# Attention mask of a GNN + MoE kernel: two AND instructions per slot become one

## The chip, the cores and the metric

One NeuronCore of a Trainium2 chip runs the whole program. The metric is the device time in microseconds (us) of one execution of the kernel. The five engines that matter here are TensorE (PE, with PEld for its weight loads), VectorE (DVE), ScalarE (ACT), GpSimd (POOL) and SyncE (SP, which only issues DMAs here). Each engine works off its own instruction list in order; they meet only through semaphores.

## What is computed

The reference is one layer: a graph attention with 16 heads over 2048 nodes, then a feed-forward part with routed experts. Only the first half is touched by the change:

```python
x = x + gnn(layernorm(x), adj, W_seq, a1, a2, W_out, b_out)
x = x + ffn(layernorm(x)[None], gate, corr_bias, w1, w2, fc1_w, fc2_w, up_w, down_w)[0]

def gnn(x, adj, W_seq, a1, a2, W_out, b_out):      # N = 2048, H = 16, DH = 32
    seq = (x @ W_seq).reshape(N, H, DH)
    score1 = einsum('nhd,d->hn', seq, a1)
    score2 = einsum('nhd,d->hn', seq, a2)
    scores = leaky_relu(score1[:, :, None] + score2[:, None, :], 0.2)
    scores = scores + (1.0 - adj)[None, :, :] * -65500.0
    attn = softmax(scores, axis=-1)
    hidden = einsum('hij,jhd->ihd', attn, seq).reshape(N, D_IN)
    return elu(hidden @ W_out + b_out)
```

The kernel uses that exp(leaky_relu(s1 + s2)) is one of two products exp(s1)·exp(s2), by the sign of s1 + s2. So per head it needs a matrix of flags "s1[i] + s2[j] > 0", ANDed with the adjacency, and multiplies values by flags in place of a softmax matrix.

## The kernel before, in words

**Units and slots.** The attention is cut into 32 units: 8 pairs of heads (`p`, `PAIRS = H // 2`), and in each pair four units `k` = 0 to 3: the head is `2p + k % 2`, the half of the 2048 target nodes is `k // 2`. The text writes a unit as (p,k). A unit's flags lie in slot `k` of a buffer with four slots: 16 rows `j` (each 128 source nodes on the partitions) by 1024 target nodes, one byte each. Seen as 32-bit words (`mw`), a row has 256 words.

**Who does what for one unit.**
- `compare`: VectorE makes rows 0 to 5 (`DVE_J = 6`) with six instructions (line 828), ScalarE rows 6 to 15 with ten (line 757).
- Mask: VectorE ANDs the flags with the adjacency `adjw`. `mask_own` (line 836) does VectorE's own six rows, 1536 words per partition, right behind the compare that made them, and waits for that compare's semaphore `dve_compared`. `mask_acts` (line 843) does ScalarE's ten rows, 2560 words, one unit later, and then counts `m_ready` up.
- TensorE multiplies (lines 1010 and 1014): for each of 8 tiles of target nodes 16 matmuls with the flags as weights and 16 with the adjacency. It waits for `m_ready`, for `sums_ready` of the unit two before (PSUM is double buffered), and at the start of each head for `lo_ready`.
- `collect` (line 850): VectorE sums the PSUM result into SBUF with three instructions.
- `combine` (lines 953, 953, 958): GpSimd scales and adds the sums. It is let go by `dve_compared`, that is by the end of a VectorE compare. In every second unit `products` (lines 943, 945) follows: GpSimd makes the next head's values, ScalarE rounds them to 16 bits (line 765), VectorE makes the low part (`low_values`, line 857) and so counts `lo_ready`.

**Order on VectorE.** It is written out by hand. In the loop body, for each k: wait for TensorE's unit (p,k), `collect(p,k)`, for k of 2 and 3 `low_values(p+1, k%2)`, then `compare(p+1,k)`, `mask_own(p+1,k)`, and `mask_acts` of the unit before. The first pair has its own order ahead of the loop (lines 908 to 929): there VectorE also patches the adjacency for nodes with no neighbour (`apply_empty_rows`, lines 448 and 450). After the last pair TensorE transposes and projects (lines 684 and 695), for which GpSimd normalises (line 669).

Of the kernel before, what the change touches and what calls it, by code (L numbers as in the profile page):

```python
# [30 lines left out]
ALU = mybir.AluOpType  # L31
# [13 lines left out]
IC = 1024  # L45
# [5 lines left out]
DVE_J = 6  # L51
# [16 lines left out]
def build(nc, x, adjT, w_seqT, a_cols, a_mask, w_out, b_out, gateT, corr, w1T, w2T, fc1T, fc2T, upT, downT,  # L68
# [6 lines left out]
    with ctx:  # L75
        def sem(name):
            return ctx.enter_context(nc.semaphore(name))
# [15 lines left out]
        def at(off, words, dt=f32):  # L93
            v = arena[:, off - O_ARENA:off - O_ARENA + words]
            return v if dt == f32 else v.bitcast(dt)
# [5 lines left out]
        adjw = at(O_ADJ, 8192, u32).rearrange("p (j i) -> p j i", j=T)  # L101
# [14 lines left out]
        mw = at(O_M, 16384, u32).rearrange("p (b j i) -> p b j i", b=MB, j=T)  # L116
# [581 lines left out]

        PAIRS = H // 2
        prod_ready, hi_copied, lo_ready = sem("prod_ready"), sem("hi_copied"), sem("lo_ready")  # L700
        dve_compared, act_compared, own_masked = sem("dve_compared"), sem("act_compared"), sem("own_masked")
        m_ready, unit_in_psum, sums_ready, sums_free = sem("m_ready"), sem("unit_in_psum"), sem("sums_ready"), sem("sums_free")
        act_passed = sem("act_passed")
        bias_copied, scaled_step = sem("bias_copied"), sem("scaled_step")
# [4 lines left out]
        with nc.Block() as block:  # L709
# [112 lines left out]
            def _(dve):  # L822
# [7 lines left out]
                    last.then_inc(dve_compared, 1)  # L830


                def mask_own(p, k):
                    cols = slice((k // 2) * IC // 4, (k // 2 + 1) * IC // 4)
                    dve.wait_ge(dve_compared, 4 * p + k + 1)
                    nc.vector.tensor_tensor(mw[:, k, 0:DVE_J, :], mw[:, k, 0:DVE_J, :], adjw[:, 0:DVE_J, cols],  # L836
                                            ALU.bitwise_and).then_inc(own_masked, 1)

                def mask_acts(p, k):
                    cols = slice((k // 2) * IC // 4, (k // 2 + 1) * IC // 4)  # L840
                    dve.wait_ge(act_compared, 4 * p + k + 1)
                    dve.wait_ge(own_masked, 4 * p + k + 1)
                    nc.vector.tensor_tensor(mw[:, k, DVE_J:, :], mw[:, k, DVE_J:, :], adjw[:, DVE_J:, cols],  # L843
                                            ALU.bitwise_and).then_inc(m_ready, 1)

                def collect(p, k):

# [25 lines left out]
                def split_low():  # L873

                    dve.wait_ge(wo_high, 1)
                    nc.vector.tensor_tensor(wo_parts[:, 1, :, :], wo_sb, wo_parts[:, 0, :, :].bitcast(f32), ALU.subtract)
                    steps[0] += 1
                    nc.vector.memset(bout_parts.bitcast(f32), 0.0).then_inc(dve_step, 1)
                    dve.wait_ge(dve_step, steps[0])
                    nc.vector.tensor_copy(bout_parts[0:1, :], bout_high[0:1, :].bitcast(f32))  # L880
                    nc.vector.tensor_tensor(bout_parts[BLOW:BLOW + 1, :], bout_sb[BLOW:BLOW + 1, :],
                                            bout_high[BLOW:BLOW + 1, :].bitcast(f32), ALU.subtract)
                    nc.vector.tensor_scalar(ones_r, ident2, 0.0, 1.0, ALU.mult, ALU.add).then_inc(wo_low, 1)

                def body(p, last=False, first=False):
                    for k in range(4):
                        if last and k == 2:
                            dve.wait_ge(sums_free, UNITS)
                            nc.vector.reciprocal(rden[:, 0:IT, :], hid[:, 0:IT, :, DH]).then_inc(rden_ready, 1)
                            split_low()  # L890
                        if last and k == 3:
                            low_of_h(dve, 0)
                            low_of_h(dve, 1)
                        if k or not first:
                            dve.wait_ge(unit_in_psum, 4 * p + k + 1)
                            collect(p, k)
                        if not last:
                            if k >= 2:
                                low_values(p + 1, k % 2)
                            compare(p + 1, k)  # L900
                            mask_own(p + 1, k)

                        if k == 0:
                            mask_acts(p, 3)
                        elif not last:
                            mask_acts(p + 1, k - 1)

                dve.sem_inc(sums_ready, 2)
                dve.wait_ge(seq_in_psum, 8)
                compare(0, 0)  # L910
                mask_own(0, 0)
                compare(0, 1)
                mask_own(0, 1)
                mask_acts(0, 0)
                low_first(0, slice(0, T_A))
                products_first(slice(T_A, T))
                low_first(1, slice(T_A, T))
                compare(0, 2)
                mask_acts(0, 1)
                apply_empty_rows((2,))  # L920
                low_values(0, 1)
                apply_empty_rows((3,))
                mask_own(0, 2)
                dve.wait_ge(unit_in_psum, 1)
                collect(0, 0)
                mask_acts(0, 2)
                compare(0, 3)
                mask_own(0, 3)
                body(0, first=True)
                with dve.Fori(1, PAIRS - 1) as p:  # L930
                    body(p)
# [1066 lines left out]
```

## Time and profile before

| | us |
|---|---|
| median of 3 runs | 1020.65 (1020.57 to 1023.06) |
| the profiled execution | 1021.08 |
| its span, first to last instruction | 1019.3 |
| attention units on TensorE, in the trace | 83.7 to about 465.5 |
| granted TensorE clock, mean | 0.998 |

The profiled execution lies 0.43 us above the median of the runs. The page lists busy time per engine and divides the span into 40 slices; the attention fills slices 4 to 18. In them PE, VectorE and ScalarE all show eights and nines, so the page alone can't say which of the three sets the pace. The groups of rows below are taken from closer views of that stretch.

### The profile page before, as it was taken

Reading aid. Unit: us, or ns where it says so; the run is one execution under the profiler, and the core shown is the slowest. Engines: PE = TensorE matmul, PEld = TensorE weight load, DVE = VectorE, ACT = ScalarE, POOL = GpSimd, SP = SyncE. Lnnn points to the kernel's source line nnn. Section 1 sums busy time; section 2 is a strip of 40 time slices with the busy share of each in tenths; the row PEclk is TensorE's granted clock in tenths of the full one; section 3 lists DMA queues with packets and bytes.
Section 4 is the critical chain, followed back from the end, with each engine's and each line's share of the span. In section 5 each row is a group of like instructions: output and inputs, shape, how many; then the busy total and the mean of one; then the engine's idle time right before and its main releaser. Section 6 shows DMA issues by size and latency. Waiting matters only on the chain.

```text
span 1019.3 us, 27487 instructions
## 1 busy us (share of the span) xinstructions
PE 987.3 (97%) x11399; PEld 889.2 (87%) x11399; DVE 765.0 (75%) x1097; ACT 662.4 (65%) x995; POOL 359.6 (35%) x312
## 2 busy tenths in 40 slices
PE   7998999999999999999999999999999999999998
PEld 6877999999999999998777888888888889988887
DVE  6799999999999999974997343458765566546554
ACT  3479999999999999814775343344355456655431
POOL 3112466676767766753531000000264000016400
PEclk9999999999999999999999999999999999999999
DMA  9931111111111111712764000020163134462332
GB/s 246 106 71 42 64 45 44 62 47 44 44 44 61 47 44 44 242 55 88 251 229 144 1 1 1 10 74 1 42 217 114 42 104 130 128 198 84 93 129 99
DMA packets 53601, 90.02 MB, mean 88 GB/s; under 512 B 5904, under 2 KB 30096, under 8 KB 52976
## 3 DMA queue, kind: packets, MB, share of 16 engines
q1 hardware_dynamic: 43104, 67.26, 19.8%
q0 software_dynamic: 7296, 12.59, 6.9%
q10 hardware_dynamic: 3088, 8.49, 2.6%
q8 instruction: 92, 1.51, 0.6%
q14 instruction: 21, 0.17, 0.0%
HBM read 74.82 MB, written 26.08 MB: 99 GB/s over the span
## 4 chain that ended last, share of the span: by engine, by line
PE 44%; DVE 5%; DMA 4%; issue 1%; ACT 1%; SPq 0%; POOL 0%; DVEq 0%; ACTq 0%
PE bank L1836 17%; PE bank L1369 17%; PE bank L1913 2%; DMA xr<-in_x 2%; DMA xs<-sorted_latent_rows 2%; PE bank L1866 1%; DVE hid L1164 1%; DVE hid L1161 1%; PE bank L1821 1%; PE bank L1819 1%; PE bank L1857 1%; PE bank L1863 1%; DVE stat L1166 1%; PE bank L1864 1%; PE bank L1867 1%
## 5 line engine op out<-in xcount | busy, mean ns | idle before, releaser
L757 ACT ACTIVATE arena<-arena 128x1024 fp8e4<-128x1024 f32 x320 | 336.9, 1135 | 2.6 <-ACT arena L749 1.6
L1010 PE MATMUL bank<-arena 128*128 128x132 f16 x4096 | 283.6, 220 | 9.2 <-DVE arena L857 6.6
L1010 PEld LDWEIGHTS bank<-arena 128*128 128x128 fp8e4 x4096 | 244.3, 97 | 11.0 <-DVE arena L857 7.8
L1369 PE MATMUL bank<-xt,up_parts 128*128 128x512 f32 x768 | 186.2, 391 | 1.9 <-DVE up_parts L1353 1.9
L953 POOL TENSOR_TENSOR arena<-arena 128x264 f32<-128x264 f32 x64 | 150.8, 2376 | 104.1 <-DVE arena L828 83.6
L1836 PE MATMUL bank<-down_parts,h_parts 128*128 128x512 f32 x768 | 184.4, 389 | 0.0
L1014 PE MATMUL bank<-arena 128*128 128x66 f16 x4096 | 172.3, 195 | 0.0
L1836 PEld LDWEIGHTS bank<-down_parts,h_parts 128*128 128x128 f32 x768 | 144.0, 188 | 29.9
L1369 PEld LDWEIGHTS bank<-xt,up_parts 128*128 128x128 f32 x768 | 142.2, 188 | 30.5 <-issue 2.1
L828 DVE TENSOR_SCALAR arena<-arena 128x1024 uint8<-128x1024 f32 x192 | 156.7, 882 | 0.0
L1014 PEld LDWEIGHTS bank<-arena 128*128 128x128 fp8e4 x4096 | 153.5, 98 | 0.0
L1343 DVE TENSOR_TENSOR relu_sb<-relu_sb 128x512 f32<-128x512 f32 x64 | 44.3, 692 | 122.3 <-ACT relu_sb L1318 114.9
L1318 ACT ACTIVATE relu_sb<-bank 128x512 f32<-128x512 f32 x64 | 38.2, 597 | 144.6 <-PE bank L1369 139.8
L1790 POOL DMA_INDIRECT sorted_latent_rows<-latent,slot_idx x32 | 35.0, 1093 | 210.0 <-DVE slot_idx L1660 192.2
L843 DVE TENSOR_TENSOR arena<-arena 128x2560 uint32<-128x2560 uint32 x32 | 102.2, 3194 | 0.0
L1337 ACT CAST down_parts<-down_sb 128x512 fp32r<-128x512 f32 x64 | 39.9, 623 | 71.4 <-PE bank L1836 65.8
L1802 POOL DMA_INDIRECT y_gathered<-sorted_expert_rows,slot_idx x32 | 32.5, 1017 | 149.1 <-DMA sorted_expert_rows<-expert_y 128.2
L1358 DVE TENSOR_TENSOR down_parts<-down_sb,down_parts 128x512 fp32r<-128x512 f32 x64 | 44.2, 691 | 49.6 <-ACT down_parts L1337 46.8
L943 POOL TENSOR_TENSOR arena<-arena 128x512 f32 (+2 forms) x32 | 49.2, 1539 | 68.8 <-ACT arena L231 29.0
L836 DVE TENSOR_TENSOR arena<-arena 128x1536 uint32<-128x1536 uint32 x32 | 56.3, 1759 | 1.1
L850 DVE TENSOR_REDUCE arena<-bank 128x198 f32<-128x396 f32 (+1 forms) x96 | 44.0, 510 | 10.1 <-PE bank L1010 10.1
L695 PE MATMUL bank<-wo_parts,hT 128*128 128x512 f32 x192 | 46.6, 391 | 0.0
(250 smaller groups left out, 1383.7 us busy)
## 6 DMA issues: line engine op xcount, KB each, us to landing
arena<-s_rows SPq DMA_DIRECT2D x32, 512.0 KB, 3.5
sorted_latent_rows<-zeros SPq DMA_DIRECT2D x1, 4992.0 KB, 18.6
xs<-sorted_latent_rows SPq DMA_DIRECT2D x39, 128.0 KB, 2.2
sorted_expert_rows<-expert_y SPq DMA_DIRECT2D x39, 128.0 KB, 1.7
arena<-in_adjT POOLq DMA_DIRECT2D x8, 512.0 KB, 27.6
xr<-in_x SPq DMA_DIRECT2D x16, 256.0 KB, 4.0
x_rows<-hid SPq DMA_DIRECT2D x16, 256.0 KB, 3.6
up_sb<-in_upT ACTq DMA_DIRECT2D x4, 1024.0 KB, 6.9
```

The source lines that it names most:

```text
L695: last = nc.tensor.matmul(bank[2 + t % 2][:, :], hT[:, t % 2, a, k, :], wo_parts[:, b, k, :], start=False, stop=(n == len(terms) - 1))
L757: last = nc.scalar.activation(m8[:, k, j, :], s1b[:, k % 2, :], ACT.Sigmoid, bias=bias_now[:, k % 2, j:j + 1], scale=STEEP, saturate=False)
L828: last = nc.vector.tensor_scalar(mu8[:, k, j, :], s1b[:, k % 2, :], neg_s2[:, 2 * p + k % 2, j:j + 1], float(ONE8), ALU.is_gt, ALU.mult)
L836: nc.vector.tensor_tensor(mw[:, k, 0:DVE_J, :], mw[:, k, 0:DVE_J, :], adjw[:, 0:DVE_J, cols], ALU.bitwise_and).then_inc(own_masked, 1)
L843: nc.vector.tensor_tensor(mw[:, k, DVE_J:, :], mw[:, k, DVE_J:, :], adjw[:, DVE_J:, cols], ALU.bitwise_and).then_inc(m_ready, 1)
L943: nc.gpsimd.tensor_tensor(vtmp[:, tiles, c * W1:c * W1 + DH], vh[:, tiles, :], val[:, tiles, bass.ds(h, 1)].to_broadcast([P, n, DH]), ALU. ...
L953: last = nc.gpsimd.tensor_tensor(scaled[:, k % 2, :, c * W1:(c + 1) * W1], sums[:, k % 2, :, c * W1:(c + 1) * W1], coef[:, h, tiles, c:c + ...
L1010: last = nc.tensor.matmul(o, m8[:, k, j, i * P:(i + 1) * P], vs[:, b, j, :], start=(j == 0), stop=(j == T - 1))
L1014: nc.tensor.matmul(od, adj8[:, ja, (k // 2) * IC + i * P:(k // 2) * IC + (i + 1) * P], vs[:, b, ja, :].rearrange("p (s c) -> p s c", s=2)[ ...
L1343: nc.vector.tensor_tensor(r, r, r, ALU.mult).then_inc(sq_ready, 1)
L1369: last = nc.tensor.matmul(bank[6 + s % 2][:, :], sa[:, s % 2, a, k, :], xt[c][:, b, k, :], start=(i == 0), stop=(i == len(mm) - 1))
L1836: last = nc.tensor.matmul(ob[t][:, :], hhl[:, s % 2, a, t * P:(t + 1) * P], sb_[:, s % 2, b, :], start=(n == 0 and (a, b) == TERMS[0]), st ...
```

## The change

One function `mask(p, k)` takes the place of `mask_own` and `mask_acts`. It waits for ScalarE's and VectorE's compares of the unit and ANDs all sixteen rows, 4096 words, in one instruction. It stands where `mask_acts` stood: one unit behind the compare. The semaphore `own_masked` goes. Calls of `mask_own` go without replacement, also in the order of the first pair.

```diff
-                def mask_own(p, k):
-                    cols = slice((k // 2) * IC // 4, (k // 2 + 1) * IC // 4)
-                    dve.wait_ge(dve_compared, 4 * p + k + 1)
-                    nc.vector.tensor_tensor(mw[:, k, 0:DVE_J, :], mw[:, k, 0:DVE_J, :], adjw[:, 0:DVE_J, cols],
-                                            ALU.bitwise_and).then_inc(own_masked, 1)
-
-                def mask_acts(p, k):
+                def mask(p, k):
                     cols = slice((k // 2) * IC // 4, (k // 2 + 1) * IC // 4)
                     dve.wait_ge(act_compared, 4 * p + k + 1)
-                    dve.wait_ge(own_masked, 4 * p + k + 1)
-                    nc.vector.tensor_tensor(mw[:, k, DVE_J:, :], mw[:, k, DVE_J:, :], adjw[:, DVE_J:, cols],
-                                            ALU.bitwise_and).then_inc(m_ready, 1)
+                    dve.wait_ge(dve_compared, 4 * p + k + 1)
+                    nc.vector.tensor_tensor(mw[:, k, :, :], mw[:, k, :, :], adjw[:, :, cols], ALU.bitwise_and).then_inc(m_ready, 1)
...
                             compare(p + 1, k)
-                            mask_own(p + 1, k)
                         if k == 0:
-                            mask_acts(p, 3)
+                            mask(p, 3)
                         elif not last:
-                            mask_acts(p + 1, k - 1)
+                            mask(p + 1, k - 1)
...
                 compare(0, 0)
-                mask_own(0, 0)
                 compare(0, 1)
-                mask_own(0, 1)
-                mask_acts(0, 0)
+                mask(0, 0)
                 low_first(0, slice(0, T_A))
                 products_first(slice(T_A, T))
                 low_first(1, slice(T_A, T))
                 compare(0, 2)
-                mask_acts(0, 1)
+                mask(0, 1)
                 apply_empty_rows((2,))
                 low_values(0, 1)
                 apply_empty_rows((3,))
-                mask_own(0, 2)
                 dve.wait_ge(unit_in_psum, 1)
                 collect(0, 0)
-                mask_acts(0, 2)
+                mask(0, 2)
                 compare(0, 3)
-                mask_own(0, 3)
                 body(0, first=True)
```

## Rows read from the trace of the kernel before

**Rows 1.** The page, part 1: busy us (share of the span) xinstructions.
```profile
PE 987.3 (97%) x11399; PEld 889.2 (87%) x11399; DVE 765.0 (75%) x1097; ACT 662.4 (65%) x995; POOL 359.6 (35%) x312
```

**Rows 2.** Busy time by windows, one window for each period of four units.
```profile
core 0: us, PE busy (x) PEld busy (x) DVE busy (x) ACT busy (x) POOL busy (x), PEclk, DMA share, GB/s
...
228.73:275.33 46.60, 46.27 (x1031) 46.09 (x1028) 46.46 (x48) 46.08 (x47) 31.81 (x21) 1.00 0.13 48
275.33:321.93 46.60, 46.26 (x1030) 46.08 (x1027) 46.46 (x48) 44.06 (x45) 31.81 (x21) 1.00 0.13 48
```

**Rows 3.** Waits of PE, 75 to 480 us: us in total, times, longest.
```profile
PE bank L1010 <- DVE arena L857: 6.6, 7, 3.6
```

**Rows 4.** Timeline of PE: start us, us, engine line op, tiles, shape, count, [idle before].
```profile
99.02 0.29 PE L1010 MATMUL bank<-arena 128*128 128x132 f16 x1 [3.62 <-DVE arena L857]
...
125.42 0.23 PE L1010 MATMUL bank<-arena 128*128 128x132 f16 x1 [1.80 <-DVE arena L850]
...
149.88 0.23 PE L1010 MATMUL bank<-arena 128*128 128x132 f16 x1 [1.25 <-DVE arena L857]
...
250.83 1.09 PE L1010 MATMUL bank<-arena 128*128 128x132 f16 x16
...
252.27 1.10 PE L1010 MATMUL bank<-arena 128*128 128x132 f16 x16
...
289.65 0.23 PE L1010 MATMUL bank<-arena 128*128 128x132 f16 x1 [0.34 <-DVE arena L857]
```

**Rows 5.** Timeline of DVE: one unit of the loop and the next one's start.
```profile
253.17 5.69 DVE L828 TENSOR_SCALAR arena<-arena 128x1024 uint8<-128x1024 f32 x6
258.90 1.76 DVE L836 TENSOR_TENSOR arena<-arena 128x1536 uint32<-128x1536 uint32 x1
260.57 3.27 DVE L843 TENSOR_TENSOR arena<-arena 128x2560 uint32<-128x2560 uint32 x1
263.76 1.37 DVE L850 TENSOR_REDUCE arena<-bank 128x198 f32<-128x396 f32 x3
265.06 4.05 DVE L828 TENSOR_SCALAR arena<-arena 128x1024 uint8<-128x1024 f32 x6
```

**Rows 6.** Timeline of DVE near the end of the attention, with GpSimd at rest.
```profile
434.56 1.76 DVE L836 TENSOR_TENSOR arena<-arena 128x1536 uint32<-128x1536 uint32 x1
436.24 2.82 DVE L843 TENSOR_TENSOR arena<-arena 128x2560 uint32<-128x2560 uint32 x1
438.97 1.38 DVE L850 TENSOR_REDUCE arena<-bank 128x198 f32<-128x396 f32 x3
```

**Rows 7.** Timeline of DVE in the first pair of heads.
```profile
86.31 5.70 DVE L828 TENSOR_SCALAR arena<-arena 128x1024 uint8<-128x1024 f32 x6
91.93 2.81 DVE L843 TENSOR_TENSOR arena<-arena 128x2560 uint32<-128x2560 uint32 x1
...
148.58 1.24 DVE L857 TENSOR_TENSOR arena<-arena 128x1056 f16<-128x1056 f32 x1
```

**Rows 8.** Timeline in narrow windows and of POOL: GpSimd's combine.
```profile
259.15 2.00 POOL L953 TENSOR_TENSOR arena<-arena 128x264 f32<-128x264 f32 x1 [1.54 <-DVE arena L828]
...
261.12 3.21 POOL L953 TENSOR_TENSOR arena<-arena 128x264 f32<-128x264 f32 x1
...
264.52 0.65 POOL L958 TENSOR_TENSOR hid<-arena 128x264 f32 x1 [0.18 <-POOL arena L953]
...
444.86 1.24 POOL L953 TENSOR_TENSOR arena<-arena 128x264 f32<-128x264 f32 x2
```

**Rows 9.** Timeline of DVE in a narrow window: one compare beside a combine instruction.
```profile
429.30 1.13 DVE L828 TENSOR_SCALAR arena<-arena 128x1024 uint8<-128x1024 f32 x1
```

**Rows 10.** Busy time by windows: one microsecond early in unit (0,1), columns as in rows 2.
```profile
101.00:102.00 1.00, 1.00 (x13) 1.00 (x12) 0.97 (x2) 1.00 (x2) 0.00 (x0) 0.50 0.00 0
```

**Rows 11.** Timeline of POOL and of PE behind unit (7,1): normalise, then transposes.
```profile
447.89 4.15 POOL L669 TENSOR_TENSOR hn<-hid,rden 128x512 f32<-128x512 f32 x2 [1.07 <-DVE rden L889]
...
452.94 1.04 PE L684 MATMUL bank<-ident,hn 128*128 128x128 f32 x8
```

More of the change, by code:

```diff
@@ L700, in build @@
         prod_ready, hi_copied, lo_ready = sem("prod_ready"), sem("hi_copied"), sem("lo_ready")
-        dve_compared, act_compared, own_masked = sem("dve_compared"), sem("act_compared"), sem("own_masked")
+        dve_compared, act_compared = sem("dve_compared"), sem("act_compared")
         m_ready, unit_in_psum, sums_ready, sums_free = sem("m_ready"), sem("unit_in_psum"), sem("sums_ready"), sem("sums_free")
```

## The prediction, made before the changed kernel was run

> **What bounds the kernel now.** I started with the page's busy shares: PE 97% of the span, VectorE 75%, ScalarE 65% [rows 1]. These are averages over stages with different limits, and the change lies in one stage, the attention. So the second view was the busy time in windows of one period (four units, one pair of heads). A period lasts 46.60 us. VectorE is busy for 46.46 of it and PE for 46.27; ScalarE is busy for 46.08 in one and 44.06 in the next [rows 2]. All three look full. What tells them apart is who waits for whom. PE waits for VectorE's line 857 seven times, 6.6 us in all, the longest 3.6 [rows 3]; in the timeline of PE this is one short stop each period, as at 289.65 us with 0.34 us idle ahead of it [rows 4]. The timeline of VectorE shows no idle time at all: each instruction starts as the one before it ends [rows 5]. So in the loop VectorE sets the pace and PE stops once each period for it.
>
> How much faster could PE go by itself? A tile's 32 matmuls repeat after 252.27 - 250.83 = 1.44 us [rows 4]; 8 tiles make a unit of 11.52 us, four units 46.08 us. VectorE's period is 46.60. So PE is only 0.52 us per period behind its own limit, and **0.52 us per period is all that any relief of VectorE can bring in the loop**.
>
> **What the change removes from VectorE, per unit.**
>
> First, one instruction's fixed cost. Without GpSimd beside them the two masks take 438.97 - 434.56 = 4.41 us from start to start [rows 6]. One mask of 4096 words: the durations 1.76 us for 1536 words and 2.82 for 2560 give (2.82 - 1.76) / 1024 = 1.035 ns a word, so 2.82 + 1536 × 1.035 ns = 4.41 us as a duration; the next instruction starts 0.09 before a mask's end (436.24 + 2.82 - 438.97), so 4.32 from start to start. Saved: **0.09 us**.
>
> Second, a wait that drains the engine. `mask_own` waits for the compare directly in front of it. It starts 0.04 us after that compare's end (253.17 + 5.69 = 258.86 against 258.90) [rows 5]. In the first pair there is one place where the mask behind a compare doesn't depend on it: line 843 at 91.93 us starts 0.08 us before the compare's end (86.31 + 5.70 = 92.01) [rows 7]. The new mask always stands in this second position, since it waits for the compare of the unit before, long done. Saved: 0.04 + 0.08 = **0.12 us**.
>
> The Trainium skill, page "VectorE: DVE Perf Modes", section "The DRAIN you can't avoid", speaks against this second saving: chaining VectorE instructions without semaphores is said to gain nothing, as "the semaphore costs nothing extra here". By that page the 0.12 would be 0. The two kinds of place in this trace differ by 0.12 us, so here I take the trace; the page's result is a rival below.
>
> Third, GpSimd's share. VectorE's mask is 0.45 us longer beside a combine: 3.27 us in the loop against 2.82 with GpSimd at rest [rows 5, 6]. The timeline of GpSimd shows how. The first line 953 starts at 259.15, 0.25 us into line 836, and ends at 261.15, 0.49 after line 836 does; the second starts at 261.12 and ends at 264.33, again 0.49 after line 843's end at 263.84. Alone two such instructions take 1.24 us [rows 5, 8]. So GpSimd's instruction waits while a VectorE mask runs, slips in at the boundary, and the VectorE instruction then starting pays 0.45. With one mask there is no boundary inside it. Counted from the mask's end, the first line 953 then ends at +0.49, the second at +1.11, and line 958 starts at +1.29 (after the gap of 0.18 of [rows 8]); VectorE's collect runs from -0.08 to +1.29. Collect doesn't pay for GpSimd: 1.37 us with it at work, 1.38 without [rows 5, 6]. Line 958 now meets the next compare (or line 857), whose price is 1.13 - 0.74 = 0.39 us; 0.74 is the undisturbed compare, since six in 4.05 us leave 0.66 from start to start and the 0.08 overlap [rows 5, 9]. So one hold of 0.45 goes and one of 0.39 comes. What lies on the ends: if line 958 slips into collect, 0.45 is saved; if it costs 0.17 more than the old one (its whole 0.65 less an overlap), a loss of 0.17; if one more instruction is paid for, a loss of 0.4. I take it as even, which the 0.39 row is nearest to.
>
> Sum per unit 0.09 + 0.12 = 0.21, per period 0.84: **VectorE's period becomes 45.76 us, below PE's 46.08**. PE becomes the bound, its stop at line 857 disappears, and of the 0.84 only 0.52 is cashed.
>
> ScalarE is next. In the later of the two windows its 45 instructions fill 44.06 us, 2.0 less than PE's limit; in the earlier one it runs 47 instructions in 46.08 us, so it is catching up on a backlog [rows 2]. It doesn't bind. The new mask wants ScalarE's rows 1.8 us earlier than line 843 did (it starts where line 836 stood), and in the first pair that is tightest: but VectorE never stood idle for them, and by the timeline the closest call that matters, `mask(0,1)` at 91.9 us, comes after ScalarE's rows as line 843 did at 91.93 [rows 7]. GpSimd's combine ends at about the mask's end + 1.94 in place of + 1.33, 0.6 us later; it is busy 31.8 of 46.6 us [rows 2], which covers that. In a unit where line 857 comes first, products wait for that line and not for combine.
>
> **What it moves in the first pair.** `mask_own(0,1)` used to run before VectorE's waits for ScalarE; its six rows are now done inside `mask(0,1)`, after compare(0,2) at 86.31. So `low_values(0,1)` ends later by 4.32 - 2.73 = 1.6 us, and PE, which stopped for it until 99.02 [rows 4], starts unit (0,1) at 100.6. Price 1.6 us on PE. But PE stops again before unit (0,3), 1.80 us until 125.42, for collect(0,1) [rows 4]. Up to that collect VectorE has as many masks in both kernels (three whole ones against three of each part), so it comes at 123.4 instead of 124.0: PE can start (0,3) at max(124.9, 125.4 - 1.80 + 1.6 = 125.2) = 125.2. The 1.6 us is swallowed. If PE lost, say, another 3 us here to its clock (3 us into unit (0,1) the granted clock still reads 0.50, the level of 1.2 GHz [rows 10], behind a stop of 3.6 us that now becomes 5.2), the start would be 128.2, and 2.5 us more than the next stop hides.
>
> The next stop is unit (1,1), which begins at 149.88 after 1.25 us of waiting for line 857 at 148.58 [rows 4, 7]. Up to there VectorE saves 5 × 0.09 + 4 × 0.12 + the 0.06 of three holds = 1.1 us, so line 857 ends at 148.7 and PE starts at 148.8; PE alone could at 125.2 + 23.04 = 148.3. **Gain at this point 1.1 us.**
>
> **From there to the end.** Unit (7,1) starts six periods later: before at 149.88 + 6 × 46.60 = 429.5, now at 148.8 + 6 × 46.08 = 425.3. The gain is 1.1 + 6 × 0.52 = **4.2 us**. After it PE runs (7,1), (7,2), the transposes and (7,3). The transposes at 452.94 need GpSimd's normalise, which ends at 447.89 + 4.15 = 452.04 [rows 11]: 0.9 us of slack. That chain starts with collect(7,1), where VectorE is as early as PE or earlier, so the slack stays. The output stage behind it follows in chains that start from the last unit, so it moves as a whole and keeps the 4.2.
>
> The profiled execution of 1021.08 us would come to 1016.9. It lies 0.43 above the median of 1020.65, so for a median I forecast 1016.5.
>
> **The rivals.**
>
> (a) The drain costs nothing, as the skill's page has it: VectorE's period is 46.60 - 4 × 0.09 = 46.24. VectorE still binds. The gain is 6 × 0.36 plus 5 × 0.09 = 2.6 us, time 1018.0. Against it speaks the place at 91.93 us. Chance 0.11.
>
> (b) GpSimd's line 958 costs 0.17 us more per unit than what it replaces: period 45.76 + 0.68 = 46.44, gain 6 × 0.16 + 0.6 = 1.6, time 1019.1. For it: line 958 would be issued within 0.1 us of the next compare, a near tie. Against it: 0.39 us was the price where the two met. Chance 0.12.
>
> (c) Slower. The three combine instructions now queue up behind one long mask and come out in a row. If VectorE pays for one more of them in each unit (0.42, the mean of 0.39 and 0.45), its period is 45.76 + 1.68 = 47.44, and the kernel loses 6 × 0.84 + 0.2 = 5.2 us: 1025.9. The point from which it decides is 0.21 us per unit, half of one such hold. Against it: collect is not longer beside GpSimd. The Trainium skill, page "GPSIMD Engine Reference", lists contention with VectorE instructions in a two-port mode or with two SBUF inputs, and collect is neither; the row of 1.37 us agrees. Chance 0.08.
>
> (d) The gain arises and is lost behind the attention, or at the start by a longer stretch at PE's low clock (it needs over 0.5 us extra to cost anything, 4.7 to cost all): no change, 1020.5. For it: the stages behind have waits for DMAs of their own. Against: these are issued after the attention's end. Chance 0.05.
>
> (e) Something unnamed, 0.04, spread evenly to both sides.
>
> **How the numbers follow.** The forecast has 0.60. Its own range is 1015.4 to 1017.6: 0.5 for collect paying off at the start or the output stage landing otherwise, 1.1 if the first pair brings nothing. With (a) and (b) it reaches up to 1019.6, 0.83 in all; I set 1015.2 to 1020.3 to take in the mixtures of (b) and (d). A measurement of this kernel can tell about 0.3%, 3.1 us. Faster by more than that: the forecast and half of (e), 0.62. Within it: (a), (b), (d), 0.28. Slower by more: (c) and half of (e), 0.10.
>
> **What would show it.** In the changed kernel's trace: one mask instruction of 4.4 us in place of 1.76 and 3.27, and starting 0.08 before the compare's end. If it is 4.85, the 0.45 is still paid inside it. PE's waits for line 857 gone after unit (1,1), and periods of 46.08 on PE. A VectorE with idle time ahead of collect, or none but earlier and earlier against PE. Line 953 starting once and ending 0.49 after the mask; the first or second compare behind collect lengthened by 0.39. Unit (0,1) starting at 100.6, unit (0,3) at 125.2. Wrong would be a period above 46.2 (a, b), or above 46.6 (c); then the lengths of collect, compare and line 857 in the loop say who pays.

## The result, and the profile after

The changed kernel takes 1018.73 us (median; 1015.78 to 1023.39) against 1021.69 for the kernel before, measured beside it. The ratio is 0.9975, 95% interval 0.9963 to 0.9986: 2.6 us less, with 1.4 and 3.8 as the ends. That is the forecast's direction, but the forecast was 4.2 us less, which lies outside the interval. In time, 1018.73 stands against 1016.5; 1.0 us of the difference is that the kernel before itself came out at 1021.69 here and not at 1020.65. The time lies inside the full range, 1015.2 to 1020.3, but above the forecast's own part of it, which ended at 1017.6: the range reaches so high only for rivals (a), (b) and (d). The trace below shows that (a) and (b) did not take place; a part of (d) did, a loss at the start, but from another cause than the one it named. That the time fell into the range is luck to that extent. By the bound of 0.3% (3.1 us) it is "no difference" rather than "faster". The profiled execution took 1018.40 us, its span 1016.6.

First the loop, since nearly all steps were about it. The timeline of VectorE of the changed kernel (start us, us, engine, line, operation, tiles, shapes, count, [idle before, who ended it]), one unit and the next compare; it answers to [rows 5]:

```profile
250.05 6.09 DVE L828 TENSOR_SCALAR arena<-arena 128x1024 uint8<-128x1024 f32 x6
256.06 4.41 DVE L837 TENSOR_TENSOR arena<-arena 128x4096 uint32<-128x4096 uint32 x1
260.39 1.38 DVE L843 TENSOR_REDUCE arena<-bank 128x198 f32<-128x396 f32 x3
261.69 4.45 DVE L828 TENSOR_SCALAR arena<-arena 128x1024 uint8<-128x1024 f32 x6
```

One mask of 4.41 us, as worked out. It starts 0.08 us before the compare's end (250.05 + 6.09 = 256.14), so the drain is gone. The mask holds no GpSimd time any more, collect doesn't either, and the compare behind it is 0.40 us longer (4.45 against 4.05 in [rows 5]). These are the three places where the forecast had them. Six periods of VectorE, from line 850 of unit (1,1) to that of (7,1), last 421.35 - 147.64 = 273.7 us, 45.62 each, against 46.59 before; the forecast was 45.76.

The waits of PE, 75 to 480 us (who waited for whom: us in total, times, longest), which answer to [rows 3]:

```profile
PE bank L998 <- DVE arena L850: 6.3, 2, 5.7
PE bank L684 <- PEq L709: 1.6, 1, 1.6
PE bank L998 <- issue: 0.2, 1, 0.2
```

Line 850 of the changed kernel is `low_values`, line 857 before. Two stops for it where there were seven: 5.7 us ahead of unit (0,1), 0.5 ahead of (1,1), none after it. Busy time by windows, one period of 46.08 us, answers to [rows 2]; PE is busy to the last digit:

```profile
core 0: us, PE busy (x) PEld busy (x) DVE busy (x) ACT busy (x) POOL busy (x), PEclk, DMA share, GB/s
226.00:272.08 46.08, 46.08 (x1027) 46.08 (x1025) 46.08 (x44) 45.74 (x46) 35.21 (x21) 1.00 0.14 48
```

PE's starts of units (0,1) and (1,1), which answer to [rows 4]:

```profile
100.63 0.29 PE L998 MATMUL bank<-arena 128*128 128x132 f16 x1 [5.72 <-DVE arena L850]
...
148.94 0.23 PE L998 MATMUL bank<-arena 128*128 128x132 f16 x1 [0.54 <-DVE arena L850]
```

Forecast were 100.6 and 148.8. In between, unit (0,3) starts at 125.21 without a stop, forecast 125.2. From compare(0,2), at 86.31 before and 86.32 after, the last collect comes at 465.53 before and at 461.66 after: 3.87 us earlier.

**So the loop did what was forecast, and still 1.3 us or more are missing.** The place where they go doesn't appear in any stretch that the prediction looked at. It is ahead of compare(0,2), where VectorE's first mask now meets GpSimd's first products. In the kernel before these are four instructions of normal length. They start inside VectorE's second run of compares, which takes 5.26 us for them where the first, without them, takes 4.06:

```profile
67.01 4.06 DVE L828 TENSOR_SCALAR arena<-arena 128x1024 uint8<-128x1024 f32 x6
...
72.78 5.26 DVE L828 TENSOR_SCALAR arena<-arena 128x1024 uint8<-128x1024 f32 x6
...
73.48 1.43 POOL L943 TENSOR_TENSOR arena<-arena 128x384 f32<-128x384 f32 x1 [28.96 <-ACT arena L231]
74.86 0.66 POOL L945 COPY arena<-arena 128x12 f32<-128x12 f32 x1
75.48 1.34 POOL L943 TENSOR_TENSOR arena<-arena 128x384 f32<-128x384 f32 x1
76.78 0.67 POOL L945 COPY arena<-arena 128x12 f32<-128x12 f32 x1
```

In the changed kernel, the same four, and VectorE's compares and mask and ScalarE's rounding beside them:

```profile
72.62 1.49 POOL L931 TENSOR_TENSOR arena<-arena 128x384 f32<-128x384 f32 x1 [29.76 <-ACT arena L231]
74.06 0.21 POOL L933 COPY arena<-arena 128x12 f32<-128x12 f32 x1
74.23 0.86 POOL L931 TENSOR_TENSOR arena<-arena 128x384 f32<-128x384 f32 x1
75.03 4.40 POOL L933 COPY arena<-arena 128x12 f32<-128x12 f32 x1
...
65.36 8.04 DVE L828 TENSOR_SCALAR arena<-arena 128x1024 uint8<-128x1024 f32 x12
74.58 4.79 DVE L837 TENSOR_TENSOR arena<-arena 128x4096 uint32<-128x4096 uint32 x1 [1.19 <-ACT arena L757]
...
79.47 0.86 ACT L769 CAST arena<-arena 128x792 f16<-128x792 f32 x1 [1.45 <-POOL arena L933]
...
84.63 0.29 DVE L861 TENSOR_TENSOR arena<-arena 128x128 f32<-128x128 f32 x1 [3.29 <-ACT arena L231]
```

A copy of twelve words takes 4.40 us, because VectorE's mask of 4.79 us lies over it: it ends at 79.43, the mask at 79.37. ScalarE waits 1.45 us for it, and behind that wait in its queue stand its last copies of the values (line 231). For these VectorE waits with its own share of the first products (line 861, 3.29 us of idle time against 1.16 before), and compare(0,2) comes behind those. A second thing differs: the twelve compares now run without a mask between them, at their undisturbed 8.04 us, and GpSimd's first instruction, started within them, ends only 0.71 us after their end at 73.40. The single executions differ in where the mask lands on the four instructions, so the price isn't the same each time.

### The profile page after: what moved, and what is told of

It reads as the page before. It is cut to its first block, busy times and chain, and to the rows that moved or that the text cites. A ratio compares the mean times of both kernels' runs of the same rounds, so it can differ in the third digit from the quotient of the medians.

```text
span 1016.6 us, 27448 instructions
## 1 busy us (share of the span) xinstructions
PE 986.0 (97%) x11399; PEld 889.2 (87%) x11399; DVE 757.0 (74%) x1065; ACT 662.5 (65%) x995; POOL 386.0 (38%) x312
## 3 DMA queue, kind: packets, MB, share of 16 engines
q8 instruction: 92, 1.51, 0.6%
## 4 chain that ended last, share of the span: by engine, by line
PE 44%; DVE 5%; DMA 3%; issue 1%; ACT 1%; SPq 0%; POOL 0%; DVEq 0%; ACTq 0%
PE bank L1824 17%; PE bank L1357 17%; PE bank L1901 2%; DMA xr<-in_x 2%; PE bank L1854 1%; DVE hid L1152 1%; DMA xs<-sorted_latent_rows 1%; DVE hid L1149 1%; DVE stat L1154 1%; PE bank L1809 1%; PE bank L1845 1%; PE bank L1851 1%; PE bank L1807 1%; PE bank L1852 1%; PE bank L1855 1%
## 5 line engine op out<-in xcount | busy, mean ns | idle before, releaser
L941 POOL TENSOR_TENSOR arena<-arena 128x264 f32<-128x264 f32 x64 | 147.6, 2326 | 83.5 <-DVE arena L828 62.8
L828 DVE TENSOR_SCALAR arena<-arena 128x1024 uint8<-128x1024 f32 x192 | 165.5, 930 | 0.0
L837 DVE TENSOR_TENSOR arena<-arena 128x4096 uint32<-128x4096 uint32 x32 | 141.6, 4424 | 1.2 <-ACT arena L757 1.2
L1331 DVE TENSOR_TENSOR relu_sb<-relu_sb 128x512 f32<-128x512 f32 x64 | 44.3, 692 | 123.4 <-ACT relu_sb L1306 123.2
L931 POOL TENSOR_TENSOR arena<-arena 128x512 f32 (+2 forms) x32 | 55.8, 1742 | 61.1 <-ACT arena L231 29.8
L695 PE MATMUL bank<-wo_parts,hT 128*128 128x512 f32 x192 | 46.6, 392 | 0.0
L1341 DVE TENSOR_TENSOR up_parts<-up_sb,up_parts 128x512 fp32r<-128x512 f32 x64 | 43.7, 685 | 1.9 <-ACT up_parts L1318 1.9
```

Source lines behind the costliest of these rows:

```text
L695: last = nc.tensor.matmul(bank[2 + t % 2][:, :], hT[:, t % 2, a, k, :], wo_parts[:, b, k, :], start=False, stop=(n == len(terms) - 1))
L828: last = nc.vector.tensor_scalar(mu8[:, k, j, :], s1b[:, k % 2, :], neg_s2[:, 2 * p + k % 2, j:j + 1], float(ONE8), ALU.is_gt, ALU.mult)
L837: nc.vector.tensor_tensor(mw[:, k, :, :], mw[:, k, :, :], adjw[:, :, cols], ALU.bitwise_and).then_inc(m_ready, 1)
L931: nc.gpsimd.tensor_tensor(vtmp[:, tiles, c * W1:c * W1 + DH], vh[:, tiles, :], val[:, tiles, bass.ds(h, 1)].to_broadcast([P, n, DH]), ALU. ...
L941: last = nc.gpsimd.tensor_tensor(scaled[:, k % 2, :, c * W1:(c + 1) * W1], sums[:, k % 2, :, c * W1:(c + 1) * W1], coef[:, h, tiles, c:c + ...
L1331: nc.vector.tensor_tensor(r, r, r, ALU.mult).then_inc(sq_ready, 1)
```

## The experiments

All medians and ratios are against the kernel before, run beside each. Three stretches of each trace carry the argument. *Input*: from ScalarE's copy of token tile 9 (line 231) to that of tile 15; from tile 8, as some expectations have it, it is 2.65 us more. *Attention*: from compare(0,2) to the last collect. *Rest*: from there to the end of the span. All in us, each from one profiled execution. The stretch ahead of tile 9 is not in the table; it moves by itself, from 66.5 to 69.0 us. In the cuts of code of this section waits and definitions are left out, and the comments are added.

| kernel | input | attention | period of VectorE | rest |
|---|---|---|---|---|
| before | 16.56 | 379.22 | 46.59 | 553.8 |
| before again (e6) | 16.60 | 379.58 | 46.59 | 554.3 |
| changed | 17.43 | 375.34 | 45.62 | 554.9 |
| changed again (e1) | 18.51 | 375.41 | 45.62 | 553.3 |
| changed, third (e10) | 18.50 | 375.65 | 45.62 | 557.7 |
| first mask split (e5) | 16.59 | 375.43 | 45.62 | 554.1 |
| the same again (e9) | 16.53 | 375.93 | 45.62 | 552.8 |
| only first mask merged (e8) | 17.94 | 379.49 | 46.59 | 552.2 |
| changed, first pair anew (e3) | 18.50 | 375.41 | 45.62 | 552.6 |
| changed, short masks (e4) | 17.79 | 374.64 | waits | 555.3 |
| changed, memset 180 words (e7) | 17.22 | 376.86 | 46.23 | 553.1 |
| changed, memset 512 words (e12) | 18.47 | 377.24 | 46.29 | 551.5 |
| two masks, placed late (e2) | 16.56 | 376.72 | 45.99 | 555.1 |
| the same again (e11) | 18.41 | 376.82 | 45.99 | 552.9 |

The last column moves by up to 6.2 us between executions, by 4.4 between two of the same kernel (e1, e10), with no order by kernel: its mean is 554.1 over the seven traces of the changed kernel and its variants e3, e4, e7 and e12, and 554.0 over the two of the kernel before. Its scatter was not followed further. Attention, period and input are steady or move for a reason.

**e1, e10: the changed kernel again.** No edit.

> The changed kernel once more, with a profile of another execution. Theory A (the gain arises in the attention, and what is missing to it behind the attention is chance of this one execution: late landings of the xr loads and one fall of TensorE's clock): collect of unit (7,3) starts again at 461.7 us (465.5 in the kernel before), but the first matmul of line 1357 can lie anywhere within 1 to 2 us of 539.7, and the time is 3.9 us below the kernel before within the scatter. Theory B (a part of the gain is lost behind the attention each time): the same 461.7, the first matmul of line 1357 again not before 539.7, and the time 2.5 us below the kernel before.

> The changed kernel for the third time. Theory C: a copy of 12 words of 4.4 us on GpSimd again, 20 to 21.2 us from the copy of tile 8 to that of tile 15, mean 2.4 us below the kernel before.

e1: median 1019.25, ratio 0.9981 (0.9965 to 0.9996); e10: 1020.27, 0.9985 (0.9975 to 0.9995). Neither theory of e1 had it right. The collect that both put at 461.7 came at 464.18. The attention took the same 375.4; it started later. This is what led to the input stage: GpSimd's copy took 4.39 us again and ScalarE waited 2.54. That was theory C, and e10's trace agrees with it (18.50 for 16.6). Its time does not reach what was expected: the mean of its runs is 0.9 us below that of the kernel before beside it (standard error 0.5), not 2.4.

```profile
76.52 4.39 POOL L933 COPY arena<-arena 128x12 f32<-128x12 f32 x1
80.87 0.86 POOL L931 TENSOR_TENSOR arena<-arena 128x384 f32<-128x384 f32 x1
81.68 0.20 POOL L933 COPY arena<-arena 128x12 f32<-128x12 f32 x1
...
81.91 0.85 ACT L769 CAST arena<-arena 128x792 f16<-128x792 f32 x1 [2.54 <-POOL arena L933]
```

**e2, e11: the new order without the merging.**

```diff
-  nc.vector.tensor_tensor(mw[:, k, :, :], ...).then_inc(m_ready, 1)
+  nc.vector.tensor_tensor(mw[:, k, 0:DVE_J, :], ...).then_inc(own_masked, 1)
+  nc.vector.tensor_tensor(mw[:, k, DVE_J:, :], ...).then_inc(m_ready, 1)
...
   pe.wait_ge(m_ready, 4 * p + k + 1)
+  pe.wait_ge(own_masked, 4 * p + k + 1)
```

> The masks stay two instructions as before, but both stand where the one mask of the changed kernel stands, behind the compare of the next unit. This keeps the saved wait and undoes the merging. Theory A (wait and fixed cost are separate savings; GpSimd slips in at the boundary of the two masks): VectorE's period is 45.62 + 4 x (0.08 for the second start + 0.45 for the hold at the boundary - 0.40 for the hold in compare) = 46.14 us, TensorE stops for about 0.06 us a period, time as the changed kernel or up to 0.5 us above. Rival (the wait costs nothing, the merging brought all): VectorE's period stays near 46.5, time within 1 us of the kernel before.

> The kernel of e2 once more. Its first mask lets GpSimd in at its boundary (19.2 us between the copies of tiles 8 and 15), and its attention took 1.3 us longer from compare(0,2) on than with merged masks. Theory C: a mean within 0.7 us of the changed kernel, above that of e9. If its lower mean of e2 (1017.2) comes back, something else speeds it up, and the traces have to say what.

e2: median 1016.58, ratio 0.9954 (0.9939 to 0.9969); e11: 1019.00, 0.9963 (0.9950 to 0.9976). The period is 45.99 in both (forecast 46.14): of the change's 0.97 us per period the order alone brings 0.60; the merging adds 0.37. Neither is the wait or the fixed cost alone, because GpSimd's holds move too. Two units of e2's loop:

```profile
250.76 6.09 DVE L828 TENSOR_SCALAR arena<-arena 128x1024 uint8<-128x1024 f32 x6
256.77 1.75 DVE L837 TENSOR_TENSOR arena<-arena 128x1536 uint32<-128x1536 uint32 x1
258.44 3.26 DVE L839 TENSOR_TENSOR arena<-arena 128x2560 uint32<-128x2560 uint32 x1
261.62 1.38 DVE L846 TENSOR_REDUCE arena<-bank 128x198 f32<-128x396 f32 x3
262.91 4.05 DVE L828 TENSOR_SCALAR arena<-arena 128x1024 uint8<-128x1024 f32 x6
266.89 1.75 DVE L837 TENSOR_TENSOR arena<-arena 128x1536 uint32<-128x1536 uint32 x1
268.56 2.81 DVE L839 TENSOR_TENSOR arena<-arena 128x2560 uint32<-128x2560 uint32 x1
```

The own mask starts 0.08 us before the compare's end in place of 0.04 after it: 0.12 a unit, 0.48 a period. The other 0.1 comes from the holds: the kernel before pays 0.45 us in the second mask of all four units, e2 pays 0.45 there in two (3.26 against 2.81) and 0.40 in two compares (6.09 against the 5.69 of [rows 5]). In the same way the merging's 0.37 is about 0.3 of fixed cost and 0.07 of holds. The rival, a wait that costs nothing, is out. The first mask in two parts is no sure cure: in e2 GpSimd slipped in at the boundary and ScalarE didn't wait; in e11 both parts caught it, the input took 18.41 us and ScalarE waited 2.41.

```profile
77.64 1.73 POOL L936 COPY arena<-arena 128x12 f32<-128x12 f32 x1
79.33 3.43 POOL L934 TENSOR_TENSOR arena<-arena 128x384 f32<-128x384 f32 x1
```

e2's profiled execution took 1019.73, the slowest of its runs, so its low median isn't explained by its trace; the repeat came out higher, with a mean of 1018.7 against 1017.2, but that is still 1.9 us below e10 beside it, and not within 0.7 of the changed kernel as expected. Over both sets of runs the mean is 1017.9 (0.4), 1.6 (0.5) below the changed kernel, although the attention takes 1.3 us longer and the input stage is as long in one of the two traces. What speeds this kernel up is not shown.

**e3: a new order for the first pair.** Rows 0 to 5 of unit (0,1) are masked in VectorE's idle time, and its low values go ahead of the patches.

```diff
   low_first(0, slice(0, T_A))
+  mask_first(slice(0, DVE_J), own_masked)      # unit (0,1)
...
-  mask(0, 1)
-  apply_empty_rows((2,))
-  low_values(0, 1)
-  apply_empty_rows((3,))
+  mask_first(slice(DVE_J, T), m_ready)         # unit (0,1)
+  low_values(0, 1)
+  apply_empty_rows((2, 3))
```

> The changed kernel, with the first pair of heads ordered anew: VectorE's six rows of unit (0,1) are masked ahead of products_first, where VectorE stands idle for ScalarE in the changed kernel (3.3 us), and low_values(0,1) goes ahead of both patches of the adjacency. Theory A: TensorE starts unit (0,1) at about 95 us in place of 100.6, its clock doesn't fall, and the next thing it meets is VectorE again: collect(0,1) or line 850 ahead of (1,1), both 1.7 us earlier than in the changed kernel. Unit (1,1) starts at 147.3 to 148.4 in place of 148.9, all later ones by as much earlier: 0.5 to 1.6 us below the changed kernel. Rival (the 5.7 us stop is a real loss on the path): 5 us below it.

Median 1019.88, ratio 0.9988 (0.9974 to 1.0001): nothing gained on the changed kernel. PE's stop ahead of (0,1) shrank from 5.7 to 1.1 us, but the time came back at units (0,3), (1,0) and (1,1), and the last collect is 375.41 us behind compare(0,2), as in e1. Both cases were wrong on what comes next. It is ScalarE:

```profile
133.83 1.38 DVE L847 TENSOR_REDUCE arena<-bank 128x198 f32<-128x396 f32 x3
137.71 1.26 DVE L854 TENSOR_TENSOR arena<-arena 128x1056 f16<-128x1056 f32 x1 [2.50 <-ACT arena L765]
...
139.03 0.23 PE L1005 MATMUL bank<-arena 128*128 128x132 f16 x1 [3.55 <-DVE arena L854]
```

VectorE waits 2.50 us for ScalarE's rounding (line 765), which stands behind 40 compares that ScalarE ran with gaps of 0.2 us at most. In all kernels with the merged mask and full masks line 850 of (1,1) comes 61.3 us after compare(0,2), whatever the order ahead of it. The changed kernel's own trace shows the same wait one unit earlier:

```profile
135.22 1.26 DVE L850 TENSOR_TENSOR arena<-arena 128x1056 f16<-128x1056 f32 x1 [0.91 <-ACT arena L765]
```

So the first 1.1 us of the forecast gain was bounded by ScalarE, at 0.95.

**e4: less VectorE work.** Rows 8 to 15 stay unmasked, so this kernel leaves out a part of the work.

```diff
-                            mask(p + 1, k - 1)
+                            mask(p + 1, k - 1, slice(0, 8))      # rows 0 to 7 only
```

> The changed kernel, but from unit (0,3) on the mask covers rows 0 to 7 only, 2048 words in place of 4096; rows 8 to 15 stay unmasked, so part of the computation is left out. VectorE gets 2.1 us back in each unit, 8.5 a period. Theory A (TensorE is the bound at 46.08 us a period): VectorE gets idle time, the time stays within 1 us of the changed kernel, the last collect at 461 to 461.7. Rival (VectorE's work still sets the pace somewhere in the loop): several us below it.

Median 1018.12, ratio 0.9972 (0.9956 to 0.9988). With 8.5 us a period taken from VectorE the attention takes 374.64 us, 0.8 less than in the changed kernel. All of that arises ahead of unit (1,1), which TensorE starts 0.9 us earlier; from there to unit (6,1) five periods take 46.08 us each in both. VectorE now waits, between 150 and 430 us 34.3 for TensorE and 20.7 for ScalarE:

```profile
DVE arena L843 <- PE bank L998: 34.3, 13, 4.0
DVE arena L850 <- ACT arena L765: 20.7, 8, 6.8
```

TensorE is the bound once VectorE's period is under 46.08 us, as the forecast had it.

**e7, e12: more VectorE work,** a memset behind each mask of pairs 1 to 6, of 180 and of 512 words.

```diff
                             mask(p + 1, k - 1)
+                        if not (first or last):
+                            dve.wait_ge(ballast_done, 4 * p + k - 3)
+                            nc.vector.memset(ballast, 0.0).then_inc(ballast_done, 1)
```

> The changed kernel with a memset of 180 words of a dead region behind each mask of pairs 1 to 6: some 0.25 us more on VectorE per unit, 1.0 us per period. Theory A (VectorE's period counts only against TensorE's 46.08): the period becomes 45.62 + 1.0 = 46.6 us, TensorE stops at line 850 again for about 0.5 us a period, time 2.5 to 3 us above the changed kernel, near the kernel before. Rival (TensorE or ScalarE bound with room, VectorE's length no matter): no change against the changed kernel.

> As e7, with 512 words: 0.13 us for 180 words becomes 0.13 + 332 x 1.04 ns = 0.48 us a unit, 1.9 us a period. Theory A: VectorE's period is 47.5 us, TensorE stops 1.4 us in each of six periods, time 7 to 8.5 us above the changed kernel. Rival (VectorE's length no matter): no change.

e7: median 1020.89, ratio 0.9996 (0.9984 to 1.0007); e12: 1021.08, 0.9988 (0.9973 to 1.0004). The sizes were off. VectorE's period rose to 46.23 and 46.29, not to 46.6 and 47.5, and the attention from 375.4 to 376.9 and 377.2. TensorE's own starts show it too: from unit (1,1) to (6,1) a period takes 46.31 and 46.32 us, in the changed kernel 46.08. That is 1.2 us in five periods, and 0.3 and 0.5 more come in the sixth, against 1.5 and 1.8 measured. So VectorE's length does count from 46.08 on; the rival is out. The times are too coarse for this: the mean of the runs is 1.4 (0.6) and 0.6 (0.7) above the changed kernel. Why did 512 words cost hardly more than 180? The timeline of VectorE in e12:

```profile
248.75 4.41 DVE L839 TENSOR_TENSOR arena<-arena 128x4096 uint32<-128x4096 uint32 x1
253.22 0.48 DVE L903 MEMSET score_columns<- 128x512 f32 x1
253.62 1.31 DVE L845 TENSOR_REDUCE arena<-bank 128x198 f32<-128x396 f32 x3
...
266.65 4.09 DVE L830 TENSOR_SCALAR arena<-arena 128x1024 uint8<-128x1024 f32 x6
```

From mask to compare the unit is 0.48 us longer than in the changed kernel, the 0.48 that were expected. But the six compares are back at 4.09 us from 4.45: GpSimd finishes nearly all of its three instructions during memset and collect, and the last one reaches only 0.2 us into the compare. So the 0.40 us really is the price of line 958 (946 in the changed kernel) running into a compare, and time in which VectorE leaves GpSimd alone removes it. In e7 a memset costs 0.13 us a unit, not the 0.25 of the expectation.

**e5, e9: the first mask as before, all others merged.**

```diff
   compare(0, 0)
+  mask_first(slice(0, DVE_J), own_masked)      # unit (0,0)
   compare(0, 1)
-  mask(0, 0)
+  mask_first(slice(DVE_J, T), m_ready)         # unit (0,0)
```

> The changed kernel, but the mask of the very first unit (0,0) stays in two instructions as in the kernel before, the first of them between the two first compares; all other masks stay merged. Theory C (formed from the traces of the first four runs: the one long mask of unit (0,0) keeps GpSimd from finishing its first products; a copy of 12 words takes 4.4 us there; ScalarE's rounding on line 769 waits for it and the end of the input stage comes 0.9 to 2.0 us later): no ScalarE wait for GpSimd ahead of line 769, no copy of 4.4 us, from the first compare to compare(0,2) 19.3 us as in the kernel before in place of 21.0, and the time 1 to 2 us below the changed kernel, 3.5 to 4.5 below the kernel before. Theory B (the loss lies behind the attention): the copy is short again, but the time is that of the changed kernel.

> The kernel of e5 once more, on the same chip as the changed kernel beside it. Theory C: 19.2 us from ScalarE's copy of token tile 8 to that of tile 15, 375.4 us from compare(0,2) to the last collect, and a mean of the runs 1 to 2 us below the changed kernel. Theory B: the same mean as the changed kernel.

e5: median 1018.08, ratio 0.9966 (0.9953 to 0.9978); e9: 1017.71, 0.9963 (0.9949 to 0.9976). The copy is short again, the input stage back at 16.6 us, the attention as short as in the changed kernel:

```profile
73.86 1.42 POOL L939 TENSOR_TENSOR arena<-arena 128x384 f32<-128x384 f32 x1 [28.98 <-ACT arena L231]
75.23 0.67 POOL L941 COPY arena<-arena 128x12 f32<-128x12 f32 x1
75.86 1.34 POOL L939 TENSOR_TENSOR arena<-arena 128x384 f32<-128x384 f32 x1
77.15 0.67 POOL L941 COPY arena<-arena 128x12 f32<-128x12 f32 x1
...
79.16 0.84 ACT L769 CAST arena<-arena 128x792 f16<-128x792 f32 x1
```

The means of all runs (standard error): before 1021.55 (0.13), changed 1019.50 (0.31), first mask split 1017.95 (0.23). The split kernel is 1.55 us (0.39) below the changed one and 3.6 below the kernel before. **It beats both.** Theory B, a loss behind the attention, is not needed. By the traces, what helps is not the cut of the mask as such (e11 has that too) but the part that stands between the two runs of compares: behind it GpSimd's four instructions get through inside the second run, which takes 5.26 us again.

**e6: the kernel before again.**

> The kernel before once more, for a second profile and for the scatter. Both theories: from compare(0,2) to the last collect 379.2 us, from the first compare to compare(0,2) 19.3 us, ratio 1 within the interval. If the stretches behind the attention (last collect to the first matmul of line 1369, and from there to the end) differ from the first profile's by 1 us or more, then such differences between single profiles are chance and carry no part of the explanation.

Median 1021.51, ratio 1.0000 (0.9989 to 1.0011). Attention 379.58 and input 16.60, as in the first profile; the rest 0.5 us longer. This profile alone wouldn't have called the rest chance; e1 and e10 together do.

**e8: the kernel before with only the first mask merged.**

```diff
   compare(0, 0)
-  mask_own(0, 0)
   compare(0, 1)
-  mask_own(0, 1)
-  mask_acts(0, 0)
...
+  nc.vector.tensor_tensor(mw[:, 0, :, :], mw[:, 0, :, :], adjw[:, :, 0:IC // 4], ALU.bitwise_and).then_inc(m_ready, 1)
   low_first(0, slice(0, T_A))
+  mask_own(0, 1)
```

> The kernel before with one edit: unit (0,0) is masked by one instruction of 4096 words behind compare(0,1), as in the changed kernel, and mask_own(0,1) moves behind low_first into the idle time there. Theory C: GpSimd's first products end behind that mask, ScalarE waits on line 769 for 1 to 2.5 us, from the first compare to compare(0,2) some 21 us in place of 19.3, and the time is 1 to 2 us above the kernel before. Theory B: no difference.

Median 1021.48, ratio 1.0004 (0.9991 to 1.0017). The trace shows the cause alone: a copy of 4.40 us, ScalarE waiting 1.95, the input at 17.94 us, 1.35 above the kernel before:

```profile
76.80 4.40 POOL L947 COPY arena<-arena 128x12 f32<-128x12 f32 x1
```

The time went up by 0.4 us with an interval from -0.9 to 1.7; 1 to 2 were expected. That holds the 1.35 but doesn't prove it; for the time the proof rests on e5 and e9.

Over all fourteen traces: the eight with the first mask merged show a GpSimd copy of 4.39 or 4.40 us and an input stage of 17.2 to 18.5; the four with the first mask as before show neither. Among the eight the price follows where the mask lands: VectorE's first compare starts 1.3 to 2.6 us after ScalarE's copy of tile 8, and the input stage grows with it, from 0.6 to 1.9 us above 16.58.

## Why the prediction was wrong, point by point

*The bound.* Right. VectorE set the pace, and relief beyond 0.52 us a period was not cashed: e4 takes 8.5 us a period from VectorE and gains 0.8 in all.

*Fixed cost and drain, 0.09 and 0.12 us a unit.* Right: the wait brought 0.12 a unit (e2) and the merging about 0.08. Here the case differs from the Trainium skill, page "VectorE: DVE Perf Modes", section "The DRAIN you can't avoid", which has the semaphore cost nothing extra. In this kernel a mask that waits for the instruction right in front of it starts 0.04 us after its end, and one that doesn't starts 0.08 before; rival (a), in which the wait cost nothing, fell with that. The gain in time, 2.6 us, is the very number of rival (a), but by chance: its period was 46.24, measured are 45.62.

*GpSimd's share.* Right: none inside the mask (4.41), none in collect (1.38), 0.40 in the compare behind it for 0.39 forecast. The sum took this exchange as even; four holds of 0.45 for four of 0.40 are 0.2 us less, which covers the 0.13 that VectorE's period gained beyond the forecast (0.97 us for 0.84). Rivals (b) and (c) fell with that.

*The first pair, PE's side.* Unit (0,1) at 100.63 for 100.6, unit (1,1) at 148.94 for 148.8. The second number was near by luck, as two errors met. VectorE got ahead by more than forecast: its collect(0,1) came at 121.45, not at 123.4, since in the twelve compares of (0,3) and (1,0), now also back to back, GpSimd's next product waited and cost them nothing:

```profile
109.17 8.04 DVE L828 TENSOR_SCALAR arena<-arena 128x1024 uint8<-128x1024 f32 x12
117.12 4.42 DVE L837 TENSOR_TENSOR arena<-arena 128x4096 uint32<-128x4096 uint32 x1
121.45 1.38 DVE L843 TENSOR_REDUCE arena<-bank 128x198 f32<-128x396 f32 x3
...
113.31 9.16 POOL L931 TENSOR_TENSOR arena<-arena 128x512 f32<-128x512 f32 x1 [22.55 <-DVE arena L828]
```

And ScalarE's backlog held VectorE back by 0.91 us at line 850 of (1,0) (e3 shows it with nothing else in the way), which the prediction saw in the windows and then declared not binding. Against the forecast's number the difference is 0.15 us; TensorE itself stood still for 0.54 there.

***The step that failed*** is "What it moves in the first pair", and with it the sum's last term, that the 4.2 us are kept whole. It followed `mask_own(0,1)` past VectorE's waits and priced that for PE. It didn't follow `mask(0,0)`. Taking away `mask_own(0,0)` lets both first compares run through (8.04 us for twelve, with no mask between). GpSimd's first products no longer get through inside them, and the first mask, 4.4 us long, comes 0.1 to 1.4 us after their end, as soon as ScalarE's ten rows are there, while GpSimd is still making the first head's values. (That VectorE "never stood idle" for ScalarE's rows no longer held either.) The prediction had the mechanism in hand, since it showed for the loop that a GpSimd instruction waits out a VectorE mask, and covered it there with GpSimd's idle share. At the start there is no such cover: line 943 feeds line 769, and line 769 stands in ScalarE's queue ahead of the last copies. The price in the traces of the changed kernel is 17.43, 18.51 and 18.50 for 16.58, that is 0.9, 1.9 and 1.9 us, mean 1.6 (1.5 with e3, e4, e7 and e12). Rival (d) named a loss at the start, but by TensorE's clock; this one came by GpSimd and ScalarE.

The account then closes: attention 379.40 to 375.47 (means), 3.9 us gained; input stage 1.6 lost; net 2.3. Measured: 2.6 by the first ratio, 2.0 (0.34) by the means of all runs. For the split kernel it gives 3.7, measured 3.6. It doesn't close for e2's kernel, as said there.

## What to carry to other kernels

When a change lengthens a VectorE instruction with two SBUF operands, look for every GpSimd instruction that can fall under it, and ask for each who waits for it. The average idle share of GpSimd says nothing about the one place where it is on the path. A mask or copy that is merged in a loop for its fixed cost need not be merged in the prologue: there the saving counts once, and a boundary between two instructions may be the only moment when another engine gets in. And a wait on the instruction directly in front has a price: putting one independent instruction between was worth more here (0.12 us) than the merging (about 0.08).

## What the runs showed of the hardware

- A GpSimd copy of 12 words per partition took 4.40 us under a VectorE AND of 4096 words, and 0.20 to 0.67 elsewhere: it is held until the mask ends. The Trainium skill, page "GPSIMD Engine Reference", section "Key points", lists contention with VectorE instructions that have two SBUF inputs; the traces agree, and in them the hold is the whole rest of the VectorE instruction.
- The hold can reach over a row of VectorE instructions. A GpSimd multiplication of 512 words, started within twelve compares that ran back to back, took 9.16 us and ended only behind the mask that followed (1.3 to 1.6 in the loop). In e10 and e12 the same instruction at the same place took 1.51; what decides is not shown.
- The other way round the price is small: a GpSimd instruction of 264 words costs the compare it meets 0.40 us. VectorE's reduction out of PSUM takes 1.37 us with GpSimd at work and 1.38 without, and all 24 memsets of e12 took 0.48 us, one of them with GpSimd at rest.
- A VectorE memset of 512 fp32 words took 0.48 us, of 180 words 0.21, but the longer one also starts 0.06 us after the mask's end and the shorter one 0.01 before it. By what they add to a unit, 0.48 and 0.13 us, a word costs 1.05 ns, about the AND's rate (1.04).
- A VectorE mask that waits for the compare directly in front starts 0.04 us after its end, one that waits for something long done 0.08 before it: 0.12 us a place, in e2 with the number of instructions unchanged.
